# Reload order, maxima units and value matmuls of a two-stage attention kernel

**Trace summary.** How to read it: one execution, slowest core, us unless ns; L and a number is a source line. 1 busy time by engine, 2 the same in 40 slices (tenths; PEclk the granted TensorE clock), 3 DMA queues, 4 the chain that set the end, 5 groups by cost and what they waited for, 6 DMA issues and landing times.

```text
span 1008.7 us, 13214 instructions
## 1 busy us (share of the span) xinstructions
PE 827.5 (82%) x5009; PEld 734.9 (73%) x5009; DVE 527.7 (52%) x979; ACT 384.7 (38%) x1036; POOL 166.8 (17%) x231
## 2 busy tenths in 40 slices
PE   7999999978887776767678999996888766766768
PEld 5879999975555666666677999996555566666668
DVE  2446666667988322222225666776898822222222
ACT  2634444437885211111113444443888411111111
POOL 6027311110000013111111221211000011111111
PEclk9999999998998888888889999998899878889888
DMA  7023231221000122222221222221100012222221
GB/s 264 1 80 102 69 102 69 102 69 63 1 1 14 35 86 101 89 99 84 95 97 56 87 81 90 94 78 68 63 1 1 20 62 94 94 94 94 94 94 53
DMA packets 27254, 74.15 MB, mean 74 GB/s; under 512 B 2732, under 2 KB 4268, under 8 KB 27192
## 3 DMA queue, kind: packets, MB, share of 16 engines
q1 hardware_dynamic: 27192, 73.31, 20.9%
HBM read 46.02 MB, written 27.26 MB: 73 GB/s over the span
## 4 chain that ended last, share of the span: by engine, by line
PE 48%; issue 32%; DVE 8%; POOL 5%; ACT 4%; DMA 2%; SPq 0%; POOLq 0%
PE PS L979 24%; PE PS L953 4%; PE PS L1123 4%; POOL xin L471 4%; DVE e_lo L778 3%; PE PS L1066 3%; ACT e_hi L563 3%; PE PS L1067 2%; PE PS L931 2%; PE PS L1050 2%; PE PS L918 2%; DVE e_hi L772 2%; PE PS L896 1%; DMA ex<-ex_kept 1%; PE PS L1109 1%
## 5 line engine op out<-in xcount | busy, mean ns | idle before, releaser
L979 PE MATMUL PS<-mm_hi,xT_hi 128*128 128x280 f32 (+3 forms) x480 | 159.9, 333 | 5.9 <-ACT aTm L536 4.2
L979 PE MATMUL PS<-mm_hi,xT_lo 128*128 128x280 f32 (+3 forms) x480 | 160.4, 334 | 0.0
L979 PE MATMUL PS<-mm_lo,xT_hi 128*128 128x280 f32 (+3 forms) x480 | 157.3, 328 | 0.0
L690 DVE TENSOR_REDUCE mpart<-PS 128x4 f32<-128x512 f32 x192 | 130.0, 680 | 29.1 <-PE PS L953 27.0
L1099 PE MATMUL PS<-ident,ex 128*128 128x128 f32 x256 | 50.2, 362 | 104.5 <-POOL ex L465 104.5
L778 DVE TENSOR_TENSOR e_lo<-e,e_hi 128x768 fp32r<-128x768 f32 x128 | 121.0, 958 | 23.7 <-ACT e_hi L563 21.1
L1099 PEld LDWEIGHTS PS<-ident,ex 128*128 128x128 f32 x256 | 40.7, 188 | 110.9 <-POOL ex L465 110.9
L826 DVE TENSOR_TENSOR pT_lo<-PS,pT_hi 128x1024 fp32r<-128x1024 f32 x32 | 39.2, 1224 | 154.5 <-ACT pT_hi L583 154.5
L559 ACT ACTIVATE e<-PS 128x768 f32<-128x768 f32 x128 | 104.4, 816 | 31.8 <-PE PS L1050 29.9
L583 ACT ACTIVATE pT_hi<-PS 128x1024 fp32r<-128x1024 f32 x32 | 32.8, 1026 | 206.2 <-PE PS L1099 206.2
L1066 PE MATMUL PS<-e_hi,ybuf 128*49 128x384 f32 x256 | 91.4, 357 | 18.5 <-DVE e_lo L778 15.7
(11 more groups left out here) (127 smaller groups left out, 1447.1 us busy)
## 6 DMA issues: line engine op xcount, KB each, us to landing
xin<-in_x SPq DMA_DIRECT2D x64, 320.0 KB, 3.4
ex_kept<-ex SPq DMA_DIRECT2D x32, 512.0 KB, 2.9
ex<-ex_kept SPq DMA_DIRECT2D x32, 512.0 KB, 4.0
out<-res SPq DMA_DIRECT2D x32, 320.0 KB, 2.3
wq_in<-in_L_xattn_Wq SPq DMA_DIRECT2D x2, 800.0 KB, 9.9
wo_in<-in_L_xattn_Wout SPq DMA_DIRECT2D x1, 1600.0 KB, 7.3
wk_in<-in_L_xattn_Wk SPq DMA_DIRECT2D x1, 960.0 KB, 5.4
wk_in<-in_L_xattn_Wk_ca SPq DMA_DIRECT2D x1, 960.0 KB, 7.4
```

Source lines behind the costliest of these rows:

```text
L690: nc.vector.tensor_reduce(mpart[:, i, n // 2, :, 2 * (n % 2):2 * (n % 2) + 2].rearrange("p s k -> p k s"), PS[:, 6 + N % 2, :].rearrange(" ...
L979: last = mul(PS[:, slot(T, k), p0:p0 + w], l[:, i % 2, j, :], rr[:, m0:m0 + w], start=(j == 0 and n == 0), stop=(n == 2), skip_group_check ...
```

**Starting point.**

| what | value |
|---|---|
| median of 3 runs | 1008.38 us (1005.32 to 1011.05) |
| profiled execution: time / span | 1010.43 / 1008.7 us |
| TensorE, VectorE, ScalarE, GpSimd busy | 82%, 52%, 38%, 17% |
| score stage, second batch, 540 to 705 us | TensorE busy 152.2 of 165 us, granted clock 0.97 |
| pair stage, second batch, 705 to 790 us | TensorE 75.6, VectorE 72.4, ScalarE 70.7 of 85 us, clock 0.95 |
| output stage, second batch, 790 to 1009 us | TensorE 155.0, VectorE 63.4, ScalarE 35.5 of 219 us, clock 0.84 |
| TensorE's weight loads of `pv` (L1066) waiting for `e_lo` | 45.5 us in all |

**Reference program.**

```python
query = hidden_states @ Wq
keyt = enc @ Wk
valt = enc @ Wv
hs = _mha(query, keyt, valt)                        # 8 heads, 124 keys
ca_q1 = jnp.einsum('btc,th->bch', ca, Wq_ca)        # 4 special tokens -> 384 rows
ca_q1 = ca_q1[:, indices, :]                        # spread to 2048 rows
ca_hs1 = _mha(ca_q1, residual, residual)            # 2048 keys: the rows of x
ca_q2 = ca_hs1 @ Wq
ca_hs2 = _mha(ca_q2, ca @ Wk_ca, ca @ Wv_ca)        # 4 keys
out = (hs + ca_hs2) @ Wout + b_out + residual
```

**Patch.** Loads of `ex` run up to four tiles ahead in SyncE's list instead of two, each behind the transposes that free its buffer; GpSimd's copies follow that order. Two tiles instead of five are gathered early. Three of a tile's six units move into its own step. `sT(0)` and `pv` wait for less, and `pv` does both `e_hi` matmuls first. Two small tensors change their layout (`tmp`, `mpart`).

```diff
+EARLY = 2
+HERE = 3
...
-        mpart = sb("mpart", [P, TILES, CT, SETS, R])
+        mpart = sb("mpart", [P, CT, SETS, R, TILES])
...
@@ sync: output stage
+                for i in range(2):
+                    sp.wait_ge(pT_ps, b * TILES + i + 1)
+                    load_ex(i + 2)
                 for i in range(TILES):
                     T = b * TILES + i
-                    if i + 2 < TILES:
-                        sp.wait_ge(pT_ps, T + 1)
-                        load_ex(i + 2)
+                    if i + 4 < TILES:
+                        sp.wait_ge(pT_ps, T + 3)
+                        load_ex(i + 4)
                     sp.wait_ge(res_made, T + 1)
                     sp.dma_start(out_rows[T * P:(T + 1) * P, :], res[:, i % 2, :]).then_inc(stored[i % 2], 16)
@@ gpsimd: output stage (gathered(i) waits for the early gather where i < EARLY, before where i < 5)
-                gathered(0)
-                gathered(1)
+                for i in range(4):
+                    gathered(i)
                 pool.wait_ge(bias_in, (b + 1) * 16)
+                pool.wait_ge(oT_ps, b * GROUPS * KT + 2)
                 for i in range(TILES):
                     add_bias(i)
-                    if i + 2 < TILES:
-                        gathered(i + 2)
+                    if i + 4 < TILES:
+                        gathered(i + 4)
@@ vector: score stage
+                for n in range(HERE):
+                    unit(0, n)
                 for i in range(1, TILES):
                     least(i - 1, 2)
-                    unit(i - 1, 0)
+                    unit(i - 1, HERE)
                     y_low(i - 1, 1)
                     least(i, 0)
                     g(i)
-                    unit(i - 1, 1)
+                    unit(i - 1, HERE + 1)
                     if i + 1 < TILES:
                         xT(i + 1)
                     y_low(i - 1, 2)
-                    unit(i - 1, 2)
+                    unit(i - 1, HERE + 2)
                     inv(i - 1)
-                    unit(i - 1, 3)
                     least(i, 1)
-                    unit(i - 1, 4)
-                    unit(i - 1, 5)
-                unit(TILES - 1, 0)
+                    for n in range(HERE):
+                        unit(i, n)
                 least(TILES - 1, 2)
-                for n in range(1, UNITS):
+                for n in range(HERE, UNITS):
                     unit(TILES - 1, n)
...
                 y_low(TILES - 1, 1)
+                y_low(TILES - 1, 2)
                 dve.wait_ge(aT_ps, 2 * b + 2)
...
-                y_low(TILES - 1, 2)
                 inv(TILES - 1)
@@ tensor: score stage, step(i): 45 matmuls, "at" counts them
-                AT = (2, 9, 16, 23, 30, 37)
-                LAST_AT = (1, 6, 11, 16, 21, 26)
+                AT = (3, 12, 21, 35, 39, 43)
...
-                                if at == 27:
+                                if at == 26:
                                     g_stack(i)
-                                if i >= 1 and at in (LAST_AT if i + 1 == TILES else AT):
-                                    unit(i - 1, (LAST_AT if i + 1 == TILES else AT).index(at))
-                                if i + 1 == TILES and at in (37, 42):
-                                    unit(i, (at - 37) // 5)
+                                if i >= 1 and at in AT:
+                                    n = AT.index(at)
+                                    unit(i - 1 if n < HERE else i, (n + HERE) % UNITS)
@@ tensor: pair stage, sT(p) and pv(p)
-                    if p < 2:
-                        pe.wait_ge(exp_made, 3 * (b + 1) * TILES)
+                    if p == 0:
+                        pe.wait_ge(exp_made, 3 * (b + 1) * TILES - 2)
+                        pe.wait_ge(yl_made, 2 * (b + 1) * TILES - 2)
+                    elif p == 1:
                         pe.wait_ge(yl_made, 2 * (b + 1) * TILES)
...
+                    if q:
+                        pe.wait_ge(ehd_made, b * PAIRS // 2 + p // 2 + 1)
+                    else:
+                        pe.wait_ge(eha_made, b * PAIRS // 2 + p // 2 + 1)
+                    for r in range(2):
+                        y = ybuf[:, kt, s * R + 2 * q + r, :]
+                        mul(PS[0:YC, 4 + 2 * q + r, 0:CAD], y, e_hi[:, p % BUFS, r * CAD:(r + 1) * CAD], start=(kt == 0), stop=(kt == TILES - 1), skip_group_check=True)
                     pe.wait_ge(elo_made, N + 1)
                     for r in range(2):
                         y = ybuf[:, kt, s * R + 2 * q + r, :]
-                        mul(PS[0:YC, 4 + 2 * q + r, 0:CAD], y, e_hi[:, p % BUFS, r * CAD:(r + 1) * CAD], start=(kt == 0), stop=(kt == TILES - 1), skip_group_check=True)
                         last = mul(PS[0:YW + 1, 4 + 2 * q + r, 0:CAD], y[:, 0:YW + 1], e_lo[:, p % BUFS, r * CAD:(r + 1) * CAD],
```

More of the change, by code:

```diff
@@ L103, in build @@
     pairs = gather_pairs()
-    early = [n for n, (i, c) in enumerate(pairs) if i < 5]
-    late = [n for n, (i, c) in enumerate(pairs) if i >= 5]
+    early = [n for n, (i, c) in enumerate(pairs) if i < EARLY]
+    late = [n for n, (i, c) in enumerate(pairs) if i >= EARLY]
     pieces = head_pieces()
@@ L170, in build @@
             pass
-        with (nc.sbuf_tensor("xT_used", [P, H], F32), nc.sbuf_tensor("tmp", [P, NH, 2, YW], F32) as tmp,
+        with (nc.sbuf_tensor("xT_used", [P, H], F32), nc.sbuf_tensor("tmp", [P, YW, NH, 2], F32) as tmp,
               nc.sbuf_tensor("tmp_rest", [P, H - 2 * NH * YW + H], F32), nc.sbuf_tensor("bias", [P, H], F32) as bias):
@@ L463, in gathered @@
                     pool.wait_ge(ex_in[i % 2], (b * GROUPS + i // 2 + 1) * 16)
-                    pool.wait_ge(p2x_made, 2 * b + (1 if i < 5 else 2))
+                    pool.wait_ge(p2x_made, 2 * b + (1 if i < EARLY else 2))
                     nc.gpsimd.tensor_tensor(ex[:, i % 2, :, NK:P], p2x[:, i, :].rearrange("p (h t) -> p h t", h=NH), ones([P, NH, NT], 1),
@@ L689, in unit @@
                     dve.wait_ge(mx_ps, N + 1)
-                    nc.vector.tensor_reduce(mpart[:, i, n // 2, :, 2 * (n % 2):2 * (n % 2) + 2].rearrange("p s k -> p k s"),
+                    nc.vector.tensor_reduce(mpart[:, n // 2, :, 2 * (n % 2):2 * (n % 2) + 2, i].rearrange("p s k -> p k s"),
                                             PS[:, 6 + N % 2, :].rearrange("p (k s n) -> p k s n", k=2, s=SETS), AX.X, ALU.max)\
@@ L733, in _ @@
                     y_low(i - 1, 2)
-                    unit(i - 1, 2)
+                    unit(i - 1, HERE + 2)
                     inv(i - 1)
-                    unit(i - 1, 3)
                     least(i, 1)
-                    unit(i - 1, 4)
-                    unit(i - 1, 5)
-                unit(TILES - 1, 0)
+                    for n in range(HERE):
+                        unit(i, n)
                 least(TILES - 1, 2)
-                for n in range(1, UNITS):
+                for n in range(HERE, UNITS):
                     unit(TILES - 1, n)
                 dve.wait_ge(mx_made, (b + 1) * UNITS_B)
-                nc.vector.tensor_reduce(mraw[:, :], mpart[:, :, :, :, :].rearrange("p i c s r -> p (c s r) i"),
+                nc.vector.tensor_reduce(mraw[:, :], mpart[:, :, :, :, :].rearrange("p c s r i -> p (c s r) i"),
                                         AX.X, ALU.max).then_inc(mraw_made, 1)
@@ L792, in heads_sum @@
                     for half in range(2):
-                        last = nc.vector.tensor_tensor(tmp[:, :, half, :], ps[:, :, half * (YW + 1):half * (YW + 1) + YW],
+                        last = nc.vector.tensor_tensor(tmp[:, :, :, half].rearrange("p d h -> p h d"), ps[:, :, half * (YW + 1):half * (YW + 1) + YW],
                                                        rl[:, c, :].unsqueeze(2).broadcast_to([P, NH, YW]), ALU.mult)
@@ L797, in heads_sum @@
                     nc.vector.tensor_reduce(s2[:, c * NH:(c + 1) * NH, 1:NT],
-                                            tmp[:, :, :, :].rearrange("p h a (q t) -> p q t (h a)", t=NT - 1), AX.X, ALU.add).then_inc(s2_made, 1)
+                                            tmp[:, :, :, :].rearrange("p (q t) h a -> p q t (h a)", t=NT - 1), AX.X, ALU.add).then_inc(s2_made, 1)
                 def soft2(n):
@@ L818, in take_p2x @@
                 def take_p2x(n):
-                    i0, i1 = ((0, 5), (5, TILES))[n]
+                    i0, i1 = ((0, EARLY), (EARLY, TILES))[n]
                     dve.wait_ge(p2x_ps, 2 * b + n + 1)
@@ L1022, in _ @@
                 pe.wait_ge(aTm_made, (b + 1) * R)
+                for n in range(HERE):
+                    unit(0, n)
                 for i in range(1, TILES):
                     step(i)
-                for n in range(2, UNITS):
+                for n in range(HERE, UNITS):
                     unit(TILES - 1, n)
@@ L1087, in gather @@
                         i, c = pairs[m]
-                        at = (i - 5 * n) * 32
+                        at = (i - EARLY * n) * 32
```

**Effect.** New time over old: 0.845, so faster.

| what | before | after |
|---|---|---|
| median | 1009.71 us (1005.32 to 1013.31, 4 runs) | 853.5 us (850.2 to 854.81, 4 runs) |
| ratio to before, 95% interval | | 0.845 [0.8406, 0.8493] |
| score stage, both batches | 166.9 + 168.0 us | 161.7 + 162.4 us |
| from there to the pair stage's first scores | 4.3 + 4.2 us | 1.5 + 1.5 us |
| pair stage | 90.3 + 91.1 us | 86.6 + 86.6 us |

The stage times are cut at the same TensorE instructions of the two profiled executions: the first score matmul, the transposes of the maxima, the first `sT`, the transposes at the pair stage's end. The output stage gave 135.1 us, the pair stage 8.2 us, the score stage with its end 16.3 us; the start of the program was 1.6 us longer, and the spans differ by 157.9 us.

What follows compares the result with a forecast made beforehand. In the output stages TensorE was taken to be bound by reloads queued behind stores in SyncE's order. 1008.4 - 126 (output) - 6 (pair stage) - 3 (score stage) + 2 (later gather) = 875 us, range 855 to 905.

Steps and rivals of the forecast that it cites:

- the wait and its follow-on: Output stages: TensorE waits 104.5 us in 28 places for late loads, then runs slow; loads issued earlier should end both.
- later gather: Output stage: gathering tile 2 later may cost 1 us a batch, 2 us in the sum.
- First term: Output stages: loads issued earlier take a pair of tiles from 25.4 to 16.4 us, 126 us over seven pairs, two batches.
- Second term: Pair stage: earlier value matmuls shorten a loop with VectorE and ScalarE each some 90% busy; 6 us.
- Third term: Score stage: moved maxima units and the shorter end of the stage give 3 us at most.
- The rival: Units stall TensorE 0.5 us a tile and GpSimd's bias additions wait as the copies did: about 1020 us; slower 0.02.

**Why the direction was right and the size too small.**

**The main cause.** The kernel got 156 us faster because, in the output stage, the reload of a tile's probabilities is issued earlier: in SyncE's list it stands behind the store of the tile five before it, and no longer behind that of the tile three before it. With this part alone (the new order of loads, that of the copies on GpSimd which follow them, and two tiles gathered early instead of five) the kernel took 877.1 us instead of 1010.1 us. In six steady pairs of tiles of the changed kernel TensorE's idle time went from 45.6 us to 0.2 us and its granted clock from 0.84 to 1.00.

**Right: the wait and its follow-on.** The forecast held that TensorE waits 104.5 us in 28 places for late loads and then runs slow behind the long ones, and that a load issued earlier, with some 8 us for what takes 4.5 us, would end both. Both ended in the steady pairs, where a load now comes as much as 13.4 us ahead of its transposes; 4.1 us of waits are left elsewhere. That the slow stretch is a matter of the idle time before it was tested: 36 matmuls without use, put into each 6 us wait of the kernel before with the loads in the old order, took the time from 1011.2 to 984.3 us, 21.6 us of it in the output stages, the granted clock of six steady pairs from 0.84 to 0.99, and the eight transposes behind the wait from 1.97 to 1.09 us. The two prices nearly add up: 104.5 us of waits and 21.6 us of clock, some of which the added matmuls left in place, are 126 us, and the new order alone gave 133.0 us. The full rate and the half rate are the two levels of 2.4 and 1.2 GHz; the Trainium skill ("TensorE: Matmul & The Clock Gate", Part 1: The HAM clock gate) says that a clock gate sets them by how busy the engine has been, and this run agrees.

**What failed: the sizes.** The forecast was 875 us, 855 to 905, from three gains: 126 us in the output stage (less 2 us for a later gather), 6 us in the pair stage and 3 us in the score stage and its end. Alone these parts measured 133.0, 13.5 and 10.3 us, so each term of the sum was too small.

**First term: the pair of tiles in the output stage.** I took 25.4 us before and 16.4 us after, 9.0 us for each of seven pairs in two batches, less 2 us for the later gather: 124 us. The period after is 15.3 us. The 0.7 us of hand-over that I added do not exist: no idle time of TensorE stands between heads, transposes and outputs in the chain of the changed kernel. And two transpose groups cost some 1.75 us there (0.88 us from the end of the heads to the output, 0.87 us between the outputs), not 2.2 us: in the kernel before the next matmul starts 0.85 us after the transposes do, before their 1.09 us are over. Six steady pairs per batch gave 10.0 us each. The stretch ahead of them, from the pair stage's end to the second pair's heads, gave 8.2 and 6.4 us although the later gather does cost: with five tiles gathered early again it is 34.2 and 33.4 us instead of 36.4 us, and the kernel took 847.9 us instead of 853.5 us, so that the 2 us taken for it were too few. This term came to 133 us, 9 us more than I had.

**Second term: the pair stage.** I took 6 us for issuing the value matmuls of the rounded half ahead of the wait for the rest half, because VectorE and ScalarE were each "some 90% busy". The table of the kernel before has less (72.4 and 70.7 of 85 us, 85% and 83%). That change alone measured 13.5 us; in its profiled execution the two pair stages are 11.5 us shorter. A share of 88%, which VectorE has in the steady part of one batch (74.1 of 84.5 us), is not a bound while an engine waits for scores within a loop: ScalarE waited 12.6 us there for TensorE's scores and waits 7.6 us with the matmuls moved, VectorE waited 8.7 us for ScalarE and waits 3.7 us, and it went to 74.4 busy us in 79.5. The free tenth was there to be had, and about half of it came.

**Third term: the score stage.** The forecast gave "3 us at most" for the moved units and the stage's end, without a reason. But there was more to gain: a quarter of the tile steps took 10.8 instead of 9.6 us. The moved maxima units alone measured 8.2 us. But it was not the units' own place that paid, and in that this gain is luck: with the load of the next x issued ahead of the store, and the units as before, the kernel took 1001.9 us and the stalls were gone; with the units moved as well it took 999.7 us, no more than the spread of these runs below that. The stalls are loads of x that land 5.2 us after their issue where some 4 us are at hand; the new places of the units happened to change when these meet other traffic, and in two further executions of that order some stalls were back. The stage's end (a reduction of 0.55 instead of 1.10 us, the first scores earlier) measured 2.1 us alone, since most of what the earlier scores gave was lost again in a longer pair stage, 1.5 us a batch of it in a wait for the first pair's difference.

**The sum.** The four parts alone gave 133.0, 13.5, 8.2 and 2.1 us, 156.8 us together, against 156.2 us for the whole: within the spread of the runs (some 2 to 4 us for each) they add up, and no other gain has to be looked for. Each was sized low, by 9, 7.5 and 7.3 us, and so the time of 853.5 us lies 21.5 us below the forecast and 1.5 us below the lower end of its range.

**The rival.** The forecast's way to a slower time was that the bias additions on GpSimd would wait as long as the copies had, and that the units would stall TensorE. In the steady pairs of the changed kernel TensorE is idle for 0.2 us of 92, and from the third tile on a step of its score stage takes 9.6 us, as the steps without a stall did before, so neither happened.

**What stays open.** That the late landings of x come from instruction loads rests on when the two meet in the traces, since no run took those away (see the last section). Whether the changed kernel can be kept free of the stalls without moving the load was not tried.

**What to carry to other kernels.**

A list that one engine works through in order, with loads and stores mixed, makes every load wait for whatever the store ahead of it waits for; put the load where its buffer becomes free, or behind a store that is done long before, and price the slow clock behind the wait as well as the wait. An engine that is busy for 88% of a loop of several engines may still have something to give (here about half of the rest), so look at what ends its idle time before taking the busy share as a bound. When stalls of one kind come at every second step only, look for a second traffic with that period before crediting the edit that made them vanish; they can vanish from a run of another edit as well. With the load of x issued earlier and five tiles gathered early, the changed kernel took 844.3 us instead of 853.4 us.

**What the runs showed of the hardware that was not expected.**

An instruction load may make a data load late. In the kernel before, single packets on the instruction queue lie at about 89, 109, 130 and 150 us, about every second tile, and the transposes of x that stalled for 1 us stand at 91.5, 112.0, 132.3 and 152.8 us; in the two score stages the seven loads of x that had such a packet under way, 2.4 to 2.6 us behind their issue, took 5.1 to 5.2 us to land, and the 23 others 3.4 to 3.6 us. With the units moved the packets fell 3.0 us or more behind the issue, and some of these loads were late and others not (5.4 and 4.0 us in one execution). The store ahead of the first took 4.9 instead of 2.9 us. With the load of x issued earlier such packets still came (at about 89 and 108 us), the loads beside them still took 5.1 and 5.2 us, and this cost nothing. The page of the profile counts 40 packets with 0.66 MB on that queue, some 16 KB each. The Trainium skill ("Runtime: NRT & Kernel Launch", Instruction fetch mechanics) says that a sequencer refills its instructions in blocks of 16 KiB through a DMA queue of its own and that the cost is mostly hidden: the size agrees, and TensorE did not stall at these packets once the load came earlier, but the data that travelled at the same time came late.

The clock has a price that the list of waits does not show: 504 matmuls without any use made the output stages of a kernel 21.6 us shorter, and where the wait was short (about 1 us) or the clock already low, added matmuls cost as much as they gave or more (1028.0 against 1010.1 us, and 843.7 against 844.3 us).
